# Attention: the output products of a unit issued one unit later, with four buffers of exponentials

## The edit

The output products of unit u are issued in the next unit's place in TensorE's program, between the second and the third score tile of the step in place of behind the third; the products of a group's last unit move into the next group, or behind the last one. `pt` has four buffers in place of two, and ScalarE waits for the products of four units before, in place of two. The copies of the finished outputs move with the products, one unit later.

```diff
+    PT = 4
-    pt = sb("pt", [P, 2, HG, HALF])
+    pt = sb("pt", [P, PT, HG, HALF])
...
                     last = pe.matmul(ps[VW * j:VW * j + DH + 1, OB, :], vgr[:, par, kt, j, :],
-                                     pt[:, u % 2, j, :], start=(kt == 0), stop=(kt == QT - 1))
+                                     pt[:, u % PT, j, :], start=(kt == 0), stop=(kt == QT - 1))
...
                     next(ahead, None)
                     step(0)
+                    if u > 0:
+                        outputs(g, par, turns, u - 1)
+                    elif not first:
+                        outputs(g - 1, 1 - par, turns, UNITS - 1)
                     next(ahead, None)
                     step(1)
-                    outputs(g, par, turns, u)
                     if u == TURN_B:
...
             group(GROUPS - 1, 1, GROUPS // 2 - 1, False, True)
+            outputs(GROUPS - 1, 1, GROUPS // 2 - 1, UNITS - 1)
             turn_outputs(GROUPS, 1, True)
...
-                    if not (first and u < 2):
-
-                        act.wait_ge(pv_done, g * UNITS + (u - 1))
+                    if not (first and u < PT):
+
+                        act.wait_ge(pv_done, g * UNITS + (u - PT + 1))
...
-                        act.activation(pt[:, u % 2, j, :], ps[:, TB + BANK[("tile", u * HG + n)], :], ACT.Exp, scale=SCALE).then_inc(exp_done, 1)
-                        if u == 0 and n == 2 and not first:
+                        act.activation(pt[:, u % PT, j, :], ps[:, TB + BANK[("tile", u * HG + n)], :], ACT.Exp, scale=SCALE).then_inc(exp_done, 1)
+                        if u == 1 and n == 1 and not first:
                             copy_outputs(g - 1, 1)
-                        if u == QT and n == 2:
+                        if u == QT + 1 and n == 1:
                             copy_outputs(g, 0)
```

## The computation

```python
# x: (4, 1024, 256); 16 heads of 16
q, k, v = split(x @ Wq + bq), split(x @ Wk + bk), split(x @ Wv + bv)
q, k = rope(q), rope(k)
scores = einsum('bhnd,bhmd->bhnm', q, k) / sqrt(256)
weights = softmax(scores, axis=-1)
inter = einsum('bhnm,bhmd->bhnd', weights, v)
```

## Baseline

| | before |
|---|---|
| time, median of 3 runs | 1340.43 us (1332.93 to 1341.85) |
| profiled execution: its own time / span | 1344.53 us / 1342.9 us |
| TensorE matmul busy | 1223.8 us (91%) |
| VectorE busy | 1023.4 us (76%) |
| ScalarE busy | 758.5 us (56%) |
| maxima, L1148 (VectorE), x512 | 606.4 us |
| exponentials, L1128 (ScalarE), x1024 | 535.8 us |
| output products, L1013 (TensorE), x2048 | 277.2 us |

### One profiled run, no edit

The page is one execution under the profiler, slowest core; times in us unless marked ns, Lnnn a source line. Parts: engine busy times, 40 slices in busy tenths (PEclk is TensorE's granted clock), DMA queues, the critical chain, the costliest instruction groups (busy, mean ns, idle before and its releaser), DMA issues. The chain is left out here.

```text
span 1342.9 us, 24424 instructions
## 1 busy us (share of the span) xinstructions
PE 1223.8 (91%) x7334; PEld 718.9 (54%) x7334; DVE 1023.4 (76%) x1290; ACT 758.5 (56%) x1392; POOL 531.8 (40%) x534
## 2 busy tenths in 40 slices
PE   5877589999999999999999999998899999999997
PEld 4745233333333333333333333326698898899887
DVE  6599878888889988888888888704668557656752
ACT  5645138787878777778787878752413322411320
POOL 3453376666676676300000000003443454355343
PEclk9999569999999999999999999958999999999999
DMA  8355712222222222211011101006723533552322
GB/s 252 68 201 214 212 45 82 67 77 81 78 64 81 74 83 65 59 44 56 24 44 45 56 24 32 2 0 224 224 25 108 129 56 85 121 99 55 107 32 32
DMA packets 113801, 115.04 MB, mean 86 GB/s; under 512 B 39889, under 2 KB 87772, under 8 KB 113760
## 3 DMA queue, kind: packets, MB, share of 16 engines
q1 hardware_dynamic: 90672, 92.86, 22.8%
q0 software_dynamic: 23088, 21.66, 8.7%
HBM read 67.00 MB, written 68.44 MB: 101 GB/s over the span
## 5 line engine op out<-in xcount | busy, mean ns | idle before, releaser
L1148 DVE TENSOR_REDUCE mx<-psum 128x1 f32<-128x1024 f32 x512 | 606.4, 1220 | 71.5 <-PE psum L998 70.5
L1128 ACT ACTIVATE pt<-psum 128x512 f32<-128x512 f32 x1024 | 535.8, 603 | 141.4 <-PE psum L985 139.0
L998 PE MATMUL psum<-kst,qst 48*128 48x512 f32 x1024 | 404.6, 476 | 15.8 <-DVE mx L1148 14.3
L985 PE MATMUL psum<-qst,kst 50*128 50x512 f32 x1024 | 387.4, 458 | 33.3 <-ACT pt L1128 18.8
L985 PEld LDWEIGHTS psum<-qst,kst 50*128 50x128 f32 x1024 | 171.1, 188 | 327.4 <-ACT pt L1128 294.9
L956 POOL DMA_INDIRECT slot_rows<-stage,where x256 | 250.8, 980 | 102.1 <-issue 68.9
L1013 PE MATMUL psum<-pt,vgr 128*17 128x512 f32 x2048 | 277.2, 614 | 0.7 <-ACT pt L1128 0.7
L998 PEld LDWEIGHTS psum<-kst,qst 48*128 48x128 f32 x1024 | 171.0, 190 | 49.1 <-DVE mx L1148 36.3
L1330 POOL COPY turn<-heads 128x256 f32 (+1 forms) x32 | 18.9, 599 | 375.1 <-PEq L1411 356.8
L1454 PE MATMUL psum<-w_high,h_high 128*128 128x256 f32 x512 | 145.0, 283 | 0.0
L1454 PE MATMUL psum<-w_high,h_low 128*128 128x256 f32 x512 | 144.2, 282 | 0.0
(11 more groups left out here) (139 smaller groups left out, 1245.1 us busy)
## 6 DMA issues: line engine op xcount, KB each, us to landing
w<-in_W SPq DMA_DIRECT2D x16, 1024.0 KB, 6.6
qst<-q_parts SPq DMA_DIRECT2D x192, 64.0 KB
kst<-k_parts SPq DMA_DIRECT2D x192, 64.0 KB
rows<-slot_rows SPq DMA_DIRECT2D x8, 1060.0 KB, 5.7
q_parts<-parts SPq DMA_DIRECT2D x16, 512.0 KB, 3.0
k_parts<-parts SPq DMA_DIRECT2D x16, 512.0 KB, 2.8
vgr<-values SPq DMA_DIRECT2D x16, 272.0 KB, 3.0
stage<-xrow POOLq DMA_DIRECT2D x32, 132.5 KB, 2.4
```

The costliest lines, as they stand in the source:

```text
L985: pe.matmul(ps[:, TB + BANK[("tile", u * HG + n)], :], kst[rows, par, j % HP, kt // 4, kt % 4 * P:(kt % 4 + 1) * P], qst[rows, par, half, ...
L998: last = pe.matmul(ps[:, SB + 2 * (slot_of(s) % 2) + half, :], qst[rows, par, qt // 4, j % HP, qt % 4 * P:(qt % 4 + 1) * P], kst[rows, par ...
L1128: act.activation(pt[:, u % 2, j, :], ps[:, TB + BANK[("tile", u * HG + n)], :], ACT.Exp, scale=SCALE).then_inc(exp_done, 1)
L1148: dve.tensor_reduce(mx[:, qt // 4, j, qt % 4:qt % 4 + 1], ps[:, SB + 2 * (slot_of(s) % 2):SB + 2 * (slot_of(s) % 2) + 2, :] .rearrange("p ...
```

## On the chip

Slower: a run takes 11.6% more time than it did.

The changed kernel took 1489.07 us (median of 4 runs, 1488.09 to 1500.59) against 1336.68 us of the kernel before in the same comparison (4 runs): a ratio of 1.1156, 95% interval 1.1104 to 1.1208. It is slower by 152 us. The profiled executions have spans of 1488.2 us and, before, 1342.9 us: 145.3 us apart, as the one before, at 1344.53 us, was slower than the median of its kernel.

What follows compares the result with a forecast made beforehand. The prediction took a ring, not one engine, to bound the 2.60 us step; a second ring of 3.15 us would add 0.55 us in 244 steps, 134 us, about 1474 us. It predicted 1480 us, range 1440 to 1580 us.

Steps and rivals of the forecast that it cites:

- That the score tiles gain nothing: Moving the products between the second and third score tile leaves that ring as long as it was: no gain expected.
- ring of score tile, products and exponentials: Chain taken to bound the 2.60 us step: score tiles and products on TensorE, exponentials on ScalarE, three banks.
- The second ring: With products between the first maximum tile's halves, the chain through VectorE's reduction takes 3.15 us, against a 2.60 us step.
- The sum: 0.55 us more in each of 244 steps with maximum tiles: 134 us, about 1474 us.
- The clock: TensorE's granted clock may fall to 0.50 for some steps; one step in six would add about 77 us.
- The price of a slow step: At the lower clock, the 1.9 us of TensorE in the ring double.
- The strongest way to the other side: Freed from the last exponential, steps shrink to VectorE's 2.35 us, giving 1280 us; chance of over 1% faster 0.05.

## Looking back

### Why the prediction was right

The main cause of the loss is the place of the output products between the two halves of a maximum tile. The first half may not start until VectorE has reduced the last tile out of the same banks, and the second half, which completes the tile, is now behind the products; so in the 244 steps (of 256) that carry maximum tiles the common step is the length of that ring, 3.27 us where it was 2.60 us. Moving only the second half behind the products, in the kernel before with nothing else changed, took 1510.13 us; putting both halves behind the products in the changed kernel took 1341.69 us, against 1331.76 us of the kernel before.

- That the score tiles gain nothing: right. The forecast said that the products between the second and third tile leave the ring of score tile, products and exponentials as long as it was. With both halves behind the products at the new place the step was 2.60 us and ScalarE waited 0.53 us, both as before, and that ring's links added up to the step: 0.98 + 0.54 + 0.65 + 0.43 us. The four buffers brought nothing: with them and with the products one unit later but at the old place, behind the third score tile and both halves, the kernel took 1357.20 us. That is 25 us over the kernel before; about 14 us of it lie in the steps with the copies of the outputs (3.25 us in place of 2.76), a cost that the forecast did not have and that the changed kernel does not show.
- The second ring, from the first half over the products, the second half and the reduction to the next first half: right in mechanism, its size a little low. Forecast 0.43 + 0.98 + 0.50 + 1.18 + 0.06 = 3.15 us. Measured, in the same order: 0.43, 0.99, 0.57, 1.18 and 0.10, together 3.27 us. The two terms that were short are the way from the second half to the start of the reduction (0.07 us; the forecast took the matmul's recorded length and left out what passes until VectorE starts) and the release from VectorE back to TensorE (0.04 us).
- The sum: 0.55 us in 244 steps gave 134 us, 1474 us. The common step grew by 0.67 us, but the mean over eight steps by 0.62, as two of the eight were already longer and grew less: the one with the copy from 2.76 to 3.25 us, the one with the transpose of the maxima from 2.81 to 3.25. 244 times 0.62 is 151 us. That this is so near the measured 152 is in part luck: in the profiles the steps with maximum tiles cost 157.1 us, the last steps, without them, gave 10.7 back, and the execution profiled before was slower than its kernel's median.
- The clock: the forecast put the time at 1480 us, 6 us over its sum, and widened the upper side in case TensorE fell to the lower level (granted clock 0.50) in some of the steps. It was there only for a few steps, and the last steps, at 0.50 before, kept 1.00; the forecast had no term for these 10.7 us. The price of a slow step was also set too high, at 1.9 us: a step at the lower level took 4.70 us (products at 206.83 and 211.53 us), 1.43 us more than one at the higher. The 6 us thus came out near by luck, for another reason than their own: what was missing was the 0.07 us per step in the mean (0.62 against 0.55, 17 us), not the clock.
- The strongest way to the other side, a step that shrinks to VectorE's 2.35 us, did not come: with the products at the old place, between the halves or ahead of both, the common step with maximum tiles was 2.60, 3.27 and 2.60 us. VectorE did not set the 2.60 us: in the kernel before, steps without maximum tiles took 2.60 us too, while the clock was still 1.00 (products at 868.91 and 871.50 us).

### What to carry to other kernels

Before moving a long instruction in an in-order queue, look for what it will stand between. If, as here, one neighbour opens a buffer that another engine must free, and the other completes the buffer that this engine waits for, the long instruction becomes a link of their ring; sum the ring's links, and compare with the step. An engine that is idle for 0.91 us of each 3.27 us step, as VectorE was, can still set the pace: halving its reductions took that step to 2.72 us. Ask whether its work lies on the ring, not how busy it is.

A ring that passes through a given set of banks keeps its length when the long instruction moves to another place on the same ring (2.60 us at either place here). Four buffers of exponentials relieve nothing when the score tiles' three banks and the maximum tiles' two slots are what is reused in each step.

### What the runs showed that was not expected

The granted clock fell within the stage, behind waits shorter than a step. In the changed kernel it was 0.98 from 200 to 205 us and 0.50 from 205 to 210, after a wait of 1.30 us of TensorE for VectorE; output products took 1.91 us at the lower level and 1.05 at the higher. Near 505 us it fell again, after a wait of 0.95 us in the step with the transposes of the outputs (0.88 from 490 to 510 us). The kernel before with only the second half moved behind the products has 0.91 and 0.92 over two windows of 100 us, while the kernel before, with shorter steps, shows 1.00 in each of its 100 us windows from 250 to 850. The longer step is not the whole of it: the kernel with both halves behind the products, whose common step is 2.60 us too, has 0.97 from 750 to 850 us. What decides it is not shown here.

The Trainium skill, "TensorE: Matmul & The Clock Gate", section "What's actually happening", has two states, 1.2 and 2.4 GHz. The rows agree: the windows at one level read 0.50 or 1.00, and the one from 210 to 220 us, at 0.75, holds products of 1.91 us and products of 1.05 us.
